# Four attention stages, the rotary projections and a quantised block of a 4-layer decoder rewritten in one change

## The chip, the cores and the metric

The kernel runs on the 8 cores of one Trainium2 chip. Its time is device microseconds of the slowest core, and shorter is better. Each core has five engines that work side by side, each on its own list of instructions: TensorE (PE in the profile, its weight loads PEld), VectorE (DVE), ScalarE (ACT), GpSimd (POOL) and SyncE (SP), which here issues the transfers. They meet through semaphores. Matrix products are written to PSUM, in eight banks of 128 x 512 fp32.

## The reference

A batch of 2 sequences of 512 tokens with 128 channels passes four layers. Each adds an attention, a cross attention to a context of 77 rows and a feed-forward part to `x`, each on a normalised `x`. The parts that the change touches, cut to what is computed:

```python
# layer 0: 16 heads of 8 channels, causal, no output matrix
att = softmax(where(causal, q @ k.T / sqrt(8), -inf)); y = att @ v
# layer 1: 16 heads of 8, relative bias, only the 32 largest scores of a row (and ties)
scores = q @ k.T / sqrt(8) + pos_bias
thresh = top_k(scores, 32)[0][..., -1:]
w = softmax(where(scores >= thresh, scores, -inf)) * head_gates
out = (w @ v) @ Wo.T + bo
# layer 2, an inner transformer of two layers: 16 heads of 64, rotary q and k
h = rmsnorm(x); x = attention(h, h, rope) + x                 # 512 x 512 scores per head
h = rmsnorm(x); x = attention(h, ctx, rope) + x               # 77 columns
x = gelu(rmsnorm(x) @ ff_w1 + ff_b1) @ ff_w2 + ff_b2 + x
# layer 2, feed-forward: bitlinear(h, w, b) = act_quant(rmsnorm(h)) @ weight_quant(w).T + b
h = gelu(bitlinear(layernorm(x), w1, b1)); x = x + bitlinear(h, w2, b2)   # 128 -> 512 -> 128
# layer 3, feed-forward: 8 linear experts, x @ w_in[e].T @ w_out[e].T
```

`act_quant` scales a row by 127 over its largest magnitude (at least 1e-5) and rounds it to whole numbers.

## The kernel before

**Work and stages.** Four cores share one sequence: each of the four runs all layers on the whole sequence, until the last two stages, which it computes for its own 128 rows only. So a core has T = 512 rows in NT = TB = 4 row tiles of P = 128, C = 128 channels, H = 16 heads. Every stage is a function that opens an `nc.Block()` with one list per engine, written out by hand, and ends with `core.end_region()`, at which all engines meet. Loops over steps `i` put the work of different row tiles (units `u`) side by side: TensorE's step `i` issues the scores of one unit and the transposes of the unit LAG steps behind. `then_inc` and `wait_ge` on named signals order the engines; `link`/`mark` order two instructions of one engine.

**Heads of 8.** `stacked_heads` (372) makes q and k in a form with 32 rows per head, split into a high and a low part, and v with 32 columns per head (L399 to L445). `self_attention` (462) runs both the causal and the top-32 attention, 16 heads by 4 row tiles = 64 units of 128 x 512 scores (causal: 128 to 512 columns wide). Causal: TensorE computes scores and adds the diagonal mask (L544, L546); VectorE takes the row maximum (L633); ScalarE the exponential with its row sum (L735); VectorE inverts the sum and divides, for two of four tiles GpSimd does (L668, L673, L620); TensorE transposes four blocks (L559), ScalarE copies them to `e_t` (L767), TensorE multiplies with v for four heads side by side (L574), ScalarE copies (L777), TensorE multiplies with the output matrix (L587) and VectorE adds to `x_sb` (L696). Top-32: TensorE puts the bias (L543) and adds the scores (L544), ScalarE copies them to `s_sb` (L744), and VectorE sorts, for two units at a time:

```python
                    found[u] = mark(nc.vector.max(best[:, u % 4, 0:8], s_sb[:, u % NW, :]))
                for r in range(1, top[2] // 8):
...
                        found[u] = mark(nc.vector.match_replace(
                            work[:, u % 2, :], best[:, u % 4, 8 * (r - 1):8 * r],
...
                        ins = nc.vector.max(best[:, u % 4, 8 * r:8 * r + 8], work[:, u % 2, :])
```

(L643, L647, L658.) Then GpSimd compares the scores with the 32nd value (L610) and multiplies the exponentials (L733) by the result (L612), ScalarE sums (L750) and divides (L756), and transposes, values and output run as above. The last two units are masked by VectorE (L679).

**Projections.** `project` (237) makes q, k and v of the wide attentions. For a rotary product TensorE computes it twice, plain (L280) and with swapped halves (L274); ScalarE copies the plain one (L299), GpSimd multiplies it by the cosines (L314), VectorE the swapped one by the sines (L327) and joins both (L337). VectorE copies v (L350). For the cross attentions the same function also spreads k over masked `keys`.

**Wide self attention.** `paired_self_attention` (801), twice: 8 pairs of heads x 4 row tiles x 2 = 128 units, scores (L843), maximum with mask on VectorE (L910), exponential with sum (L944), division on GpSimd (L900), transposes (L852), copy (L954), values of a pair over four steps (L864), copy (L963), output product per pair (L877, the last with the bias L879), and an addition to `x_sb` after each pair (L927). `paired_context_attention` (1108) does the cross attentions with 77 keys (scores L1148).

**Quantised block.** `normalise` (127), with the products of four of layer 3's experts in it (`beside=expert_products(0)`, L2532, L2539); `bit_feed_forward` (1909) in two regions: scaling and rounding of all four tiles at once (L1931 to L1960), then per tile first product, GELU and squares on ScalarE (L2014, L2021), and after all four tiles one power on GpSimd (L2036), widths (L2088 to L2096), rounding in pairs (L2046 to L2054), transposes, second product, two additions (L2069, L2074). Another `normalise` follows with the other four experts.

**Lines that the rows name besides.** `normalise` starts its block at L143, has a power on GpSimd (L192) and WARM = 3 filler products on TensorE (L210); `make_masks` builds masks on GpSimd during the first heads' projections (L2274). `project` starts its block at L259. L2501 is the block of the small projection ahead of the quantised block.

## Time and profile before

| | |
|---|---|
| time, median of 3 runs | 1280.43 us (1269.56 to 1297.72) |
| the profiled execution's own time | 1271.76 us |
| its span, slowest core | 1270.0 us (the cores 1253.3 to 1270.0) |
| TensorE busy | 1013.1 us, 80%, 4163 products |
| its weight loads | 527.6 us, 42% |
| VectorE busy | 793.9 us, 63%, 2074 instructions |
| ScalarE busy | 617.1 us, 49%, 1325 |
| GpSimd busy | 457.7 us, 36%, 438 |
| DMA | 37.0 MB, mean 29 GB/s |

Busy time is the sum of an engine's instructions; the ends of TensorE's products are modelled. As stages end with a barrier, a share over the whole span says little: the times of the stages (core 4, the slowest) add up. Causal attention 28.4 to 119.4, top-32 attention 193.3 to 526.9, the two wide self attentions 711.4 to 829.6 and 953.3 to 1073.2, their projections 678.6 to 711.4 and 920.4 to 953.3, the cross attentions' projections 835.2 to 856.0 and 1080.0 to 1100.7, the quantised block with both normalisations 1168.1 to 1214.5.

### The profile page before, as it was taken

What the parts mean: (1) busy time and instruction counts of PE and PEld (TensorE: products, weight loads), DVE (VectorE), ACT (ScalarE), POOL (GpSimd) and SP (SyncE); (2) the same over time, 40 slices, a digit from 0 to 9 for tenths busy, and PEclk for the clock granted to TensorE, in tenths of its full rate; (3) what the DMA queues carried; (4) which work ended last, traced back from release to release, by engine and by line L of the source; (5) the groups of instructions that cost most, each with busy time, mean ns of one, the idle gap of its engine ahead of it and who ended that gap; (6) DMA issues with size and microseconds to landing.
All of it is one profiled execution on the core that took longest, in us unless ns stands there. A gap on an engine that the chain in (4) does not pass through costs nothing. (4 is left out here: it accounts for less than half of the span.)

```text
span 1270.0 us, 14202 instructions; the slowest of 8 cores (1253.3 to 1270.0 us)
## 1 busy us (share of the span) xinstructions
PE 1013.1 (80%) x4163; PEld 527.6 (42%) x4163; DVE 793.9 (63%) x2074; ACT 617.1 (49%) x1325; POOL 457.7 (36%) x438
## 2 busy tenths in 40 slices
PE   6998697666677665878978899979899999798456
PEld 2554342322232222454653344447434444465244
DVE  4564568999989999282137744366295442853545
ACT  3674234556656566234322677624337774352221
POOL 4232003566556565151005533353074332621001
PEclk9587795677777776889999999988998998898565
DMA  2300603000000000060001000001110000003000
GB/s 76 120 1 3 231 0 133 1 1 0 0 1 1 1 0 1 7 209 1 1 1 50 1 1 1 1 2 66 36 80 1 2 1 1 1 1 133 0 1 2
DMA packets 8286, 37.02 MB, mean 29 GB/s; under 512 B 913, under 2 KB 1425, under 8 KB 6802
## 3 DMA queue, kind: packets, MB, share of 16 engines
q1 hardware_dynamic: 8210, 36.12, 8.2%
q8 instruction: 34, 0.56, 0.2%
q14 instruction: 42, 0.34, 0.1%
HBM read 36.05 MB, written 0.07 MB: 28 GB/s over the span
## 5 line engine op out<-in xcount | busy, mean ns | idle before, releaser
L559 PE MATMUL bank<-const_sb,e_sb 128*128 128x128 f32 x416 | 91.9, 351 | 104.5 <-ACT e_t L767 98.1
L910 DVE CUSTOM_DVE_ANT_0 w_e<-bank,key_add 128x512 f32<-128x512 f32 x128 | 87.7, 687 | 104.4 <-PE bank L852 99.8
L610 POOL TENSOR_SCALAR s_sb<-s_sb,xn 128x512 f32<-128x512 f32 x62 | 96.8, 1561 | 146.4 <-DVE xn L658 146.4
L900 POOL TENSOR_SCALAR w_e<-w_e,xn 128x512 f32<-128x512 f32 x128 | 88.0, 692 | 131.8 <-DVE xn L918 131.8
L192 POOL TENSOR_TENSOR rstd<-spread,minus_half 128x4 f32<-128x4 f32 (+1 forms) x19 | 18.5, 972 | 320.6 <-DVE spread L161 229.8
L658 DVE MAX8 xn<-work 128x8 f32<-128x512 f32 x192 | 122.3, 677 | 0.0
L559 PEld LDWEIGHTS bank<-const_sb,e_sb 128*128 128x128 f32 x416 | 58.5, 177 | 126.4 <-ACT e_sb L756 112.4
L543 PE MATMUL bank<-arena,const_sb 128*128 128x512 f32 x128 | 97.3, 852 | 2.9 <-PEq L387 2.9
L954 ACT ACTIVATE w_et<-bank 128x512 f32<-128x512 f32 x128 | 76.0, 596 | 47.3 <-PE bank L852 46.5
L944 ACT ACTIVATE w_e<-w_e,xn 128x512 f32<-128x512 f32 x128 | 91.8, 717 | 2.6 <-DVE xn L910 2.6
L744 ACT ACTIVATE s_sb<-bank 128x512 f32<-128x512 f32 x64 | 37.9, 592 | 101.5 <-PE bank L544 101.5
L647 DVE MATCH_REPLACE8 work<-xn,work 128x512 f32<-128x512 f32 x128 | 85.3, 672 | 0.0
L852 PEld LDWEIGHTS bank<-const_sb,w_e 128*128 128x128 f32 x512 | 54.4, 141 | 71.3 <-issue 38.1
L314 POOL TENSOR_TENSOR rope_part<-rope_raw,arena 128x512 f32<-128x512 f32 (+1 forms) x64 | 75.7, 1205 | 20.9 <-ACT rope_raw L299 17.3
L210 PE MATMUL bank<-const_sb 128*128 128x512 f32 x90 | 57.9, 795 | 30.6 <-DMA const_sb<-in_constants 8.3
L612 POOL TENSOR_TENSOR e_sb<-s_sb,e_sb 128x512 f32<-128x512 f32 x62 | 78.9, 1272 | 5.2
L843 PE MATMUL bank<-arena 64*128 64x512 f32 x256 | 74.2, 664 | 5.5 <-DVE xn L910 3.4
L852 PE MATMUL bank<-const_sb,w_e 128*128 128x128 f32 x512 | 76.4, 283 | 0.7 <-ACT w_et L954 0.7
L544 PE MATMUL bank<-k,q 32*128 32x512 f32 (+3 forms) x128 | 71.4, 558 | 2.9 <-PEq L387 2.9
L864 PE MATMUL bank<-w_et,v 128*64 128x512 f32 x256 | 67.7, 615 | 4.9 <-ACT w_et L954 4.9
L544 PEld LDWEIGHTS bank<-k,q 32*128 32x128 f32 x128 | 28.8, 225 | 93.8 <-issue 82.9
L230 ACT ACTIVATE xn_t<-bank 128x256 f32<-128x256 f32 (+1 forms) x12 | 4.4, 366 | 116.0 <-PE bank L215 116.0
(370 smaller groups left out, 2126.6 us busy)
## 6 DMA issues: line engine op xcount, KB each, us to landing
arena<-in_ffn SPq DMA_DIRECT2D x8, 1024.0 KB, 9.8
arena<-in_relative SPq DMA_DIRECT2D x16, 448.0 KB, 12.0
arena<-in_cross SPq DMA_DIRECT2D x8, 896.0 KB, 10.8
arena<-in_self SPq DMA_DIRECT2D x8, 512.0 KB, 7.9
small_sb<-in_early SPq DMA_DIRECT2D x1, 2139.0 KB, 14.2
arena<-in_ffn SPq DMA_DIRECT2D x4, 409.0 KB, 6.7
small_sb<-in_late SPq DMA_DIRECT2D x1, 1504.5 KB, 6.6
arena<-in_first SPq DMA_DIRECT2D x1, 1030.0 KB, 9.9
```

Source lines behind the costliest of these rows:

```text
L543: nc.tensor.matmul(out, top[0], top[1](h, qt), start=True, stop=False)
L544: ins = nc.tensor.matmul(out, q_of(h, qt), k_of(h)[:, :n], start=not top, stop=not causal)
L559: ins = nc.tensor.transpose(t_bank[u % NT2][:, k * P:(k + 1) * P], e_sb[:, u % NE, k * P:(k + 1) * P], ident)
L610: core.pool_chain.link(pool, nc.gpsimd.tensor_scalar(s, s, best[:, u % 4, top[2] - 1:top[2]], None, ALU.is_ge))
L612: nc.gpsimd.tensor_tensor(e, s, e, ALU.mult).then_inc(sig["kept"].sem, sig["kept"].step())
L647: found[u] = mark(nc.vector.match_replace(work[:, u % 2, :], best[:, u % 4, 8 * (r - 1):8 * r], s_sb[:, u % NW, :] if r == 1 else work[:, ...
L658: ins = nc.vector.max(best[:, u % 4, 8 * r:8 * r + 8], work[:, u % 2, :])
L852: ins = nc.tensor.transpose(t_bank[u % NT2][:, c * P:(c + 1) * P], e_sb[:, u % NE, c * P:(c + 1) * P], ident)
L900: nc.gpsimd.tensor_scalar(e, e, rden[:, u:u + 1], 1.0, ALU.mult, ALU.mult).then_inc(sig["norm_rows"].sem, sig["norm_rows"].step())
L910: nc.vector.tensor_tensor_reduce(out=e_sb[:, u % NE, :], in0=s_bank[u % NS][:], in1=key_add, scale=-scale, scalar=3.0e38, op0=ALU.add, op1 ...
L944: nc.scalar.activation(e, e, ACT.Exp, bias=least[:, u:u + 1], scale=-1.0, accum_out=den[:, u:u + 1]).then_inc(sig["exp_done"].sem, sig["ex ...
L954: nc.scalar.activation(e_t[:, (2 * p + h) % NTS, :, qt * P:(qt + 1) * P], t_bank[u % NT2][:].rearrange("p (k q) -> p k q", q=P), ACT.Copy) ...
```

## The change

- **Top-32:** `self_attention` is split into `causal_attention` and `top_attention`. In the latter VectorE runs MAX8 on the copied scores (`first`), then GpSimd compares them with the 8th value into a bfloat16 mask, and TensorE adds mask x -2^111 into the score bank (`bar_first`); MAX8 on the bank (`second`), a second mask with the 16th value, -2^100 (`bar_second`); MAX8 and one MATCH_REPLACE8 (`third`), MAX8 (`fourth`). ScalarE counts, by a Relu with a row sum, how many entries were pushed down, and once per four units VectorE finds from the count and the list where the 32nd value stands (`smallest`). ScalarE makes a mask of the entries below it and shifts the scores, TensorE transposes both into one bank, and the exponential is taken after the transposing. The row sum comes as a ninth column of v, set to 1; the division follows on the transposed output. The v projection moves from `stacked_heads` into the first four steps; the output matrix is applied once at the end, and `head_gates` is multiplied onto it whole.
- **Causal:** a step is one row tile of two heads, tiles in the order 0, 3, 1, 2; no row sums, no divisions of exponentials: v gets its bias and a column of ones by a one-row product in `stacked_heads`. ScalarE copies the transposes of one head, VectorE those of the other. The output is transposed back, divided and added.
- **Wide:** steps of two units, LAG 2 steps instead of 5 units, 8 exponential buffers instead of 6. The output products of all pairs add up in one bank with the bias first; the last pair's values, copies and outputs run in halves; one addition at the end.
- **Projections:** VectorE multiplies both products out of PSUM (`straight`, `swapped`), GpSimd adds, ScalarE takes v. `idle` puts 2 or 4 filler products behind the cross projections.
- **Fillers:** `keep_busy` issues products whose result is not read, in `stacked_heads` (3), in the first steps of the causal, top-32 and context stages.
- **Quantised block:** one region, no `normalise` ahead of it, statistics and scale inside; tiles 0 and 1 are rounded by VectorE in the first half and by GpSimd in the second, GpSimd computes power, limit and scale per tile; the subtraction of the rounding constant goes into ScalarE's copies. The eight expert products stand in TensorE's list between its steps.

```diff
+def keep_busy(core, n, bank):
+    for _ in range(n):
+        core.nc.tensor.matmul(bank[:], core.ident, core.warm, start=True, stop=True)
...
 def project(...):
+            for _ in range(idle):
...
+                keep_busy(core, 1, core.bank[i % NB])
...
+                nc.gpsimd.tensor_tensor(dst, rope[2][:, n % RING, :nd], rope[3][:, n % RING, :nd], ALU.add).then_inc(
+                    sig["rope_done"].sem, sig["rope_done"].step())
...
+                nc.vector.tensor_tensor(rope[2][:, n % RING, :nd], core.bank[i % NB][:, :nd],
                                         rope[0][plain[i][5]][:, :nd], ALU.mult).then_inc(
                     sig["cos_done"].sem, sig["cos_done"].step())
...
 def stacked_heads(...):
+            for n in range(KINDS * GROUPS):
...
+                if which == 2:
+                    ins = nc.tensor.matmul(core.bank[n % RING][:], v_row[0], v_row[1], start=False, stop=True)
...
+            keep_busy(core, 3, core.bank[RING])
...
+def causal_attention(...):
+    order = [[0, 3, 1, 2]] * (PAIRS - 1) + [[3, 2, 1, 0]]
...
+            def scores(i):
...
+                if i >= 2:
+                    pe.wait_ge(sig["exp_done"].sem, sig["exp_done"].at(2 * (i - 1)))
...
+            for i in range(steps):
+                if i + 1 < U:
+                    scores(i + 1)
+                if i < 4:
+                    keep_busy(core, 1, y_bank)
+                if 0 <= i - LAG < U:
+                    turns(i - LAG)
...
+def top_attention(...):
+    NS, NW, NL, NET = 4, 10, 12, 8
+    LATE = 7
...
+            def bar_first(u):
+                pe.wait_ge(sig["first_masked"].sem, sig["first_masked"].at(u + 1))
+                nc.tensor.matmul(s_bank[u % NS][:], barred[0], first_mask[:, u % 2, :], start=False,
+                                 stop=True, skip_group_check=True).then_inc(sig["first_barred"].sem, sig["first_barred"].step())
...
+            for i in range(STEPS):
+                if 0 <= i - 2 < U:
+                    bar_second(i - 2)
+                if i + 1 < U:
+                    place_bias(i + 1)
+                    scores(i + 1)
...
+                    values(b, c)
+                if i < U:
+                    bar_first(i)
...
+                if 0 <= i - LATE < U:
+                    turn(i - LATE)
...
+            def third(u):
+                dve.wait_ge(sig["second_barred"].sem, sig["second_barred"].at(u + 1))
+                link(dve, nc.vector.max(best[:, u % NL, 16:24], s_bank[u % NS][:]))
+                nc.vector.match_replace(work[:, u % 2, :], best[:, u % NL, 16:24], s_bank[u % NS][:], -3.0e38).then_inc(
+                    sig["third_done"].sem, sig["third_done"].step())
...
+            for i in range(STEPS):
+                if i < U:
+                    first(i)
+                if 0 <= i - 1 < U:
+                    second(i - 1)
+                if 0 <= i - 2 < U:
+                    third(i - 2)
+                if 0 <= i - 3 < U:
+                    fourth(i - 3)
+                    if (i - 3) % BATCH == BATCH - 1:
+                        smallest((i - 3) // BATCH)
...
+            def mask_first(u):
...
+                nc.gpsimd.tensor_scalar(first_mask[:, u % 2, :], s_sb[:, u % NW, :], best[:, u % NL, 7:8], None,
+                                        ALU.is_ge).then_inc(
+                    sig["first_masked"].sem, sig["first_masked"].step())
...
+                    number(i - 3)
...
+                    exps(i - LATE - 1)
...
+                    prepare(i - LATE)
...
+                    take_scores(i + 1)
...
 def paired_self_attention(...):
+    NS, NE, NT2, NTS = 4, 8, 2, 4
+    LAG = 2
...
+            for n in range(-1, STEPS + LAG):
+                if n + 1 < STEPS:
+                    scores(2 * n + 2)
+                if n >= LAG:
+                    turn(2 * (n - LAG))
+                    turn(2 * (n - LAG) + 1)
...
+            last_values(0)
+            out(LAST - 1)
+            last_values(1)
+            last_out(0)
+            last_out(1)
...
+            nc.vector.tensor_tensor(held, held, y_bank[:], ALU.add)
...
 def bit_feed_forward(...):
+            multiply_expert(0)
+            multiply_expert(1)
+            for t in range(NT):
+                turn(t)
...
+            for e in range(2, 6):
+                multiply_expert(e)
+            for t in range(NT + 1):
+                if t < NT:
+                    turn_hidden(t)
+                if t < 2:
+                    multiply_expert(6 + t)
+                if t >= 1:
+                    second(t - 1)
...
+                link(pool, nc.gpsimd.tensor_tensor(core.rstd[:, at], core.spread[:, at], core.minus_half[:, at],
+                                                   ALU.pow))
+                link(pool, nc.gpsimd.tensor_scalar(limit2[:, at], core.rstd[:, at], 127.0e5, None, ALU.mult))
...
+                nc.gpsimd.tensor_scalar(scale2[:, at], inverse2[:, at], 127.0, limit2[:, at], ALU.mult,
+                                        ALU.min).then_inc(sig["scaled"].sem, sig["scaled"].step())
...
-        normalise(core, core.x_sb, ident, loads=[(load["late"], 16)], beside=expert_products(0))
...
-        normalise(core, core.x_sb, ident, loads=[(load["late"], 16)], beside=expert_products(1))
+        normalise(core, core.x_sb, ident, loads=[(load["late"], 16)])
```

In `top_attention`, `U` is 64, `BATCH` 4 and `NB` 16.

## Rows read from the trace of the kernel before

**Rows 1.** windows view: one stage each, busy us of each engine
```profile
core 4: us, PE busy (x) PEld busy (x) DVE busy (x) ACT busy (x) POOL busy (x), PEclk, DMA share, GB/s
15.00:28.40 13.40, 10.54 (x24) 4.48 (x24) 8.92 (x12) 9.28 (x16) 11.57 (x10) 0.98 0.00 0
28.40:119.40 91.00, 86.76 (x448) 46.86 (x448) 52.78 (x164) 60.54 (x196) 24.80 (x32) 0.71 0.14 44
179.80:193.30 13.50, 10.54 (x24) 4.48 (x24) 9.26 (x16) 9.28 (x16) 0.00 (x0) 1.00 0.00 0
193.30:526.90 333.60, 228.25 (x616) 90.42 (x616) 297.23 (x712) 189.34 (x385) 175.00 (x124) 0.74 0.03 13
678.60:711.40 32.80, 28.74 (x64) 11.75 (x64) 29.62 (x37) 11.94 (x20) 22.65 (x16) 1.00 0.00 1
711.40:829.60 118.20, 111.45 (x584) 52.65 (x584) 52.60 (x201) 85.69 (x201) 44.01 (x64) 1.00 0.00 1
835.20:856.00 20.80, 14.95 (x52) 7.76 (x52) 19.25 (x35) 7.25 (x17) 16.17 (x17) 0.95 0.00 1
...
1168.10:1214.50 46.40, 26.20 (x120) 21.36 (x120) 24.15 (x73) 9.81 (x21) 5.77 (x6) 0.56 0.00 0
```

**Rows 2.** the costliest groups of the top-32 stage, from the page, part 5
```profile
L610 POOL TENSOR_SCALAR s_sb<-s_sb,xn 128x512 f32<-128x512 f32 x62 | 96.8, 1561 | 146.4 <-DVE xn L658 146.4
...
L658 DVE MAX8 xn<-work 128x8 f32<-128x512 f32 x192 | 122.3, 677 | 0.0
...
L647 DVE MATCH_REPLACE8 work<-xn,work 128x512 f32<-128x512 f32 x128 | 85.3, 672 | 0.0
```

**Rows 3.** timeline, top-32 stage: start us, length us, engine, line, tiles
```profile
198.29 1.29 DVE L643 MAX8 xn<-s_sb 128x8 f32<-128x512 f32 x2 [5.11 <-ACT s_sb L744]
...
301.85 1.26 DVE L643 MAX8 xn<-s_sb 128x8 f32<-128x512 f32 x2
...
508.67 0.75 DVE L679 SCALAR_TENSOR_TENSOR e_sb<-s_sb,xn,e_sb 128x512 f32<-128x512 f32 x1
```

**Rows 4.** timeline: a dear GpSimd compare, and short linked VectorE operations
```profile
15.92 1.94 POOL L2274 TENSOR_SCALAR key_add<-key_add 128x512 f32<-128x512 f32 x1
...
1193.57 0.16 DVE L2092 TENSOR_TENSOR amax<-amax,r 128x4 f32<-128x4 f32 x1 [1.12 <-POOL r L2036]
1193.77 0.17 DVE L2093 TENSOR_SCALAR amax<-amax 128x4 f32<-128x4 f32 x1
```

**Rows 5.** groups of the causal stage by shape: engine, line, tiles, count, mean ns
```profile
L735 ACT ACTIVATION_READ_ACCUMULATOR e_sb<-bank,xn 128x1 f32 x64 | 14.5, 226 | 0.0
...
L633 DVE TENSOR_REDUCE xn<-bank 128x1 f32<-128x512 f32 x16 | 11.0, 687 | 6.8 <-PE bank L546 6.6
```

**Rows 6.** timeline of the first wide self-attention stage
```profile
762.21 1.08 PE L864 MATMUL bank<-w_et,v 128*64 128x512 f32 x4
...
763.22 0.66 PE L852 MATMUL bank<-const_sb,w_e 128*128 128x128 f32 x4
...
820.97 3.65 PE L864 MATMUL bank<-w_et,v 128*64 128x512 f32 x16 [0.69 <-ACT w_et L954]
...
828.76 0.69 DVE L927 TENSOR_TENSOR y_sb<-y_sb,bank 128x512 f32<-128x512 f32 x1 [8.18 <-PE bank L879]
```

**Rows 7.** the rotary lines: duration in ns as min/median/max
```profile
L337 DVE TENSOR_TENSOR arena<-rope_part,rope_swapped x48: 675/740/1794, 683.0 to 1099.4; 128x512 f32<-128x512 f32 x48
...
L314 POOL TENSOR_TENSOR rope_part<-rope_raw,arena x64: 342/1267/2410, 680.8 to 1097.2; 128x512 f32<-128x512 f32 x48, 128x77 f32<-128x77 f32 x16
```

**Rows 8.** timeline: first scores of a context stage; expert products; quantised block
```profile
856.23 5.66 PE L1148 MATMUL bank<-keys,arena 128*128 128x154 f32 x24 [5.74 <-PEq L259]
...
1168.57 6.75 PE L2532 MATMUL bank<-arena 128*128 128x128 f32 x32 [1.18 <-PEq L2501]
...
1176.74 0.69 DVE L1931 TENSOR_TENSOR sq<-xn 128x512 f32<-128x512 f32 x1 [0.52 <-PEq L143]
...
1187.63 0.63 ACT L2021 ACTIVATE sq<-bhid 128x512 f32<-128x512 f32 x1
```

1217 lines of the change are left out of this document (704 added, 513 removed).

## The prediction, made before the kernel after was run

> **What bounds the kernel now.** The page's chain of waits names only the last few instructions, so I read the windows view first, one window per stage. A stage ends with a barrier of all engines, so the stages add, and each is looked at for the engine that fills it [rows 1]. The top-32 attention, 193.3 to 526.9, is 333.6 us, a quarter of the span, and VectorE is busy in 297.2 of them. The two wide attentions (118.2 the first, the second alike) are TensorE's: 111.5 busy. The causal attention takes 91.0 with no engine full but TensorE's modelled 86.8, at a granted clock of 0.71. The rotary projection (32.8, twice) is filled by TensorE 28.7 and VectorE 29.6; the cross projection (20.8, twice) by VectorE 19.3. The quantised block with its two normalisations is 46.4 with TensorE at 0.56, no engine busy for 60% of it: a chain of small steps. The groups view gives durations [rows 2, 5], the timeline what follows what [rows 3, 4, 6, 8], the view by line the spread of one operation [rows 7].
>
> **Top-32 attention.** Now VectorE sorts from 198.29 to 508.67 [rows 3], 310.4 us or 4.85 per row tile: four MAX8, three MATCH_REPLACE8 each with a value load, and small ones. The head and tail around it are 23.2. The change keeps four MAX8 and one MATCH_REPLACE8; two replacements become a compare on GpSimd and a bfloat16 matmul that pushes the found columns down in the bank. Per tile, at steady state:
> VectorE: two MAX8 take 1.26 together though each lasts 0.68 [rows 2, 3], so 0.60 apart, 2.4 for four; the replacement with its load 0.67 plus 0.07, less overlap, 0.7; a wait on its own list 0.1; six small operations per four tiles, 0.20 apart when linked (0.16 and a step to the next [rows 4]), on up to 100 elements, which I round up to 1.6, so 0.4. Together 3.6. Three of these now read PSUM; a 512-element reduction from a bank takes 0.687, a MAX8 from SBUF 0.677 [rows 2, 5], so no surcharge.
> GpSimd: two compares. The same compare takes 1.56 [rows 2]; with 0.1 between, 3.3. Bounds: 1.94 for the dearest 128x512 scalar operation [rows 4] gives 4.1; 0.69, which the 64 of the wide stage average [rows 1], gives 1.6. The operation is the same but for its output type, so I take 1.56.
> ScalarE: five operations per tile before, 189.3/64 = 2.96 [rows 1], and five after: 3.0.
> TensorE at its upper clock: sixteen records of 512 fp32 columns, two heads side by side, take 3.65 [rows 6], so 0.43 per record. Bias two records 0.86; scores one record, at most 0.43, I take 0.33; two bars in bfloat16, 0.21 each (estimate, half an fp32 record); four transposes 0.44 (four in 0.66, with 0.2 of latency [rows 6]); four narrow bfloat16 products 0.2; values, four heads side by side at 128 columns, 0.21. That is 2.5, and four waits at 0.15 (762.21 to 763.22 is 1.01 for 0.86 of work [rows 6]) make 3.1. At the lower clock, 1.2 GHz, a 128-column record takes 0.21 (32 in 6.75 [rows 8]) and not 0.11, all columns twice the time: 5.5.
> So a tile takes 3.75 at 2.4 GHz (VectorE, and 0.15 for hand-overs that just miss, since GpSimd at 3.3 and TensorE at 3.1 follow closely) and 5.5 at 1.2 GHz, where TensorE becomes the bound. The stage is granted 0.74 now, the wide one 1.00 [rows 1]; I take 0.90, a fifth of the time at the lower level: 1/(0.8/3.75 + 0.2/5.5) = 4.0. Head and tail: the first tile needs one score instead of two, the last one two mask round trips of about 2.3 and a longer output chain; I take 22. 22 + 63 x 4.0 = 274: **-60** (all at 2.4 GHz -75; at 4.8 per tile -9).
>
> **Causal attention.** Two heads per step, 32 steps; the row sum comes as a column of V. ScalarE loses 64 accumulator reads of 0.226 [rows 5], VectorE 64 reciprocals and 32 multiplies, GpSimd its 24.8 us [rows 1]; VectorE takes half of the copies. Scores of a step wait for the exponentials two steps before, so two steps cost one loop: scores with the diagonal 0.7, transposes until 1.2, VectorE's copy 0.5, two maxima (0.69 at 512 columns [rows 5], 0.45 at the mean width) and the second exponential: 3.3, or 1.65 a step; 2.1 with TensorE's parts doubled. At a clock near today's 0.71, 1.85. 32 x 1.85 = 59, plus 10 for head, filler matmuls and tail: 69. **-22** (1.65: -28; 2.4: -4).
>
> **Heads' projections.** In the causal layer a row for V's bias adds 8 records of 0.43 to a stage that TensorE's 24 records pace: +3.4, the three filler matmuls behind them lying beside the last stacks. In the top-32 layer 8 records leave (they run in its first four steps), VectorE's 9.3 then paces 13.5: -2.6. **+1**.
>
> **Wide attention.** TensorE's instructions stay the same: per 8 tiles 32 transposes, 4 score pairs, 4 value steps and 8 output records, 11.3 us of columns and some 16 waits of 0.15, 13.7 or 1.72 a tile, and the trace has (820.97 - 711.4)/64 = 1.71 [rows 1, 6]. The new order cannot shorten this. VectorE's eight additions per layer cost nothing now (52.6 busy of 118.2). What goes is tail: the last values begin at 820.97 and the last addition ends at 829.45 [rows 6], 8.5 us for copy, output and bias in series. In halves, two waits of about 1.7 go: -3.5 a layer, **-7** (0 to -14).
>
> **Rotary projections.** VectorE multiplies from PSUM twice per product and GpSimd adds; ScalarE takes V. Self: TensorE's 64 records make 27.5, VectorE 32 products at 0.60 = 19, GpSimd 16 additions of 1.27 [rows 7] = 20: 27.5 + 2.7 = 30.2, -2.6 each, **-5**. VectorE's join takes 0.675 alone and up to 1.79 beside GpSimd, whose product goes from 1.27 to 2.41 [rows 7]. The Trainium skill's "GPSIMD Engine Reference", section Key points, says that GpSimd shares its SBUF interfaces with VectorE and that they contend when a VectorE instruction has two SBUF inputs; the trace agrees, with 0.675 against 1.79. By that rule the new additions, next to VectorE instructions with one operand in PSUM, keep 1.27 and TensorE stays the bound; at the row's 2.41 GpSimd would need 39 and the two layers would lose 12.
> Cross: 20.8, VectorE's. After, TensorE is last: 14.7 plus four fillers of 0.86, 18.8 with the start. The next stage's first 24 score records take 5.66 at the lower clock [rows 8]; warmed they would take 3.1. Together -4.5, less what other fillers cost at the head: -3.5 each, **-7** (+2 to -10). The masked context stage gets the same: **-1**.
>
> **Quantised block.** Its normalisation goes (from about 1168.4 to 1176.7 [rows 8]); scaling, rounding and transposing run tile by tile. New path, each step from its nearest like: statistics 1.5 and power 1.1 (VectorE's wait for one is 1.12 [rows 4]), subtract, maximum (0.69 each [rows 5, 8]) and five linked small steps of 0.2, 2.3; rounding and transposes 2.0, copy and first product 1.0; four tiles at ScalarE's two passes of 0.63 [rows 8], 5.5; GpSimd's three one-column operations per tile behind it until 17.5; last rounding, transposes, copy, product and sum 3: 20.5. The eight expert products (two halves of 6.75 and about as much [rows 8], each now ahead of a transpose) go into TensorE's waits. With a plain normalisation of 6.5, 27: **-19** (-12 if a one-column GpSimd operation costs 1.0).
>
> **Sum.** -60 - 22 + 1 - 7 - 5 - 7 - 1 - 19 = -120. The profiled execution took 1271.8 in all, its span 1270.0; 1152 after. The median shown, 1280.4, is 0.7% above it: 1152 x 1.007 = 1160, and since each term was rounded towards the smaller gain I say 1158. About 2% (26 us) is what a measurement of this kernel tells from no change.
>
> **Rivals.** (A) GpSimd's round trip paces the top-32 stage: each compare sits between a MAX8 and a matmul, and TensorE's queue holds a bar behind the next tile's bias. For it: 3.3 against 3.6, and bars are issued in order. Against: two tiles of slack in the lists. At 4.5 per tile the stage is 305 and the whole 1190. The Trainium skill's "GPSIMD Engine Reference", section Engine selection, would keep elementwise work off GpSimd, about twice as slow on two inputs; 1.27 against 0.675 agrees [rows 7].
> (B) TensorE stays at 1.2 GHz there. For it: 0.74 and 0.71 granted today. Against: more work in less time. 5.5 per tile gives a stage of 368 and, with a causal one of 77, 1263; with half of the excess 1212.
> (C) All stages run at 2.4 GHz and hand-overs are free: -75, -28, -14, -6, -10, -22, +1: 1120.
> (D) Slower than before: the compares with bfloat16 output cost far more than 1.56. They come twice per tile, so the stage is 22 + 63 x 2 x (c + 0.1); to eat the other gains of 60 too it must reach 394, 5.9 per tile, c = 2.85, and for slower by 2% 419, c = 3.05: 1306. No 128x512 GpSimd scalar operation exceeds 1.94 [rows 4].
> (E) The wide order does nothing: +7, within the range.
>
> **Chances.** Forecast 0.62; A 0.15; B 0.09; C 0.10; D 0.02; the rest 0.02. A at its likeliest and C lie inside 1115 to 1205, which leaves B, D and the edges of A out. Faster by over 2% (below 1255): all but D and the worst of B, 0.95; same 0.03; slower 0.02.
>
> **What would show it.** Right: a top-32 stage of 265 to 285 with VectorE over 85% busy and 64 instead of 192 replacements; compares at 1.56; a causal stage near 69; wide stages within 5 of today's; rotary additions at 1.27; cross projections ended by TensorE; under 30 us from the quantised block's start to the state space. Wrong: VectorE waiting for TensorE in the top-32 stage with the clock under 0.8, or GpSimd without idle time there.

## The result and the profile after

The changed kernel takes 1155.24 us (median of 4 runs, 1127.34 to 1224.21), the kernel before 1275.95 (4 runs). The ratio is 0.8864, with a 95% interval of 0.8763 to 0.8966: 11% faster. Its median holds executions in which the cores of one die ran at a lower granted clock than the others (1224.21: 0.83 against 0.94); the ratio leaves these out. Like against like stand the two profiled executions, 1271.8 before and 1127.3 now, spans 1270.0 and 1125.6: **-144**, where the sum of the prediction said -120.

The windows view of the kernel after, one window per stage, answers to [rows 1] (the slowest core, now core 2):

```profile
core 2: us, PE busy (x) PEld busy (x) DVE busy (x) ACT busy (x) POOL busy (x), PEclk, DMA share, GB/s
14.10:32.60 18.50, 18.11 (x38) 6.46 (x38) 8.67 (x12) 9.29 (x16) 10.43 (x10) 1.00 0.00 0
32.60:102.30 69.70, 58.61 (x488) 34.87 (x488) 43.84 (x108) 43.32 (x100) 0.00 (x0) 0.93 0.17 54
...
165.40:176.30 10.90, 9.68 (x22) 4.10 (x22) 8.58 (x13) 6.99 (x12) 0.00 (x0) 1.00 0.01 2
176.30:437.80 261.50, 213.92 (x1374) 110.35 (x1398) 229.45 (x500) 199.51 (x388) 198.40 (x129) 0.95 0.05 17
...
588.70:617.30 28.60, 27.70 (x64) 12.08 (x64) 20.04 (x32) 4.78 (x8) 20.02 (x16) 1.00 0.00 0
617.30:729.20 111.90, 109.65 (x600) 54.06 (x600) 47.45 (x193) 84.53 (x202) 43.68 (x64) 1.00 0.00 1
729.20:733.50 4.30, 3.46 (x10) 1.60 (x10) 2.07 (x12) 1.17 (x3) 1.02 (x1) 1.00 0.01 4
733.50:752.30 18.80, 18.37 (x60) 9.27 (x60) 14.89 (x33) 1.18 (x2) 14.68 (x17) 1.00 0.00 0
...
1044.60:1070.10 25.50, 21.23 (x121) 16.73 (x122) 16.37 (x58) 9.91 (x21) 9.85 (x19) 0.81 0.00 1
```

The same cuts through the trace before give the terms of the sum; both layers of the inner transformer are added:

| part | before | after | change | predicted |
|---|---|---|---|---|
| top-32 attention | 333.6 | 261.5 | -72.1 | -60 |
| causal attention | 91.0 | 69.7 | -21.3 | -22 |
| heads' projections, both | 27.0 | 29.4 | +2.4 | +1 |
| wide self attention, both | 238.0 | 223.8 | -14.2 | -7 |
| the normalisations behind it | 12.6 | 8.6 | -4.0 | 0 |
| rotary self projection, both | 65.7 | 57.3 | -8.4 | -5 |
| cross projection and context stage, both | 127.8 | 119.6 | -8.2 | -7 |
| layer 1's middle (526.9 to 678.7) | 151.8 | 150.9 | -0.9 | -1 |
| quantised block to state space | 46.4 | 25.5 | -20.9 | -19 |
| rest | | | +4.1 | 0 |

The first window starts 0.9 earlier than before, which makes the difference of the spans -144.4. Of the rest, 2.8 lie in layer 0 between the attentions, where this core was granted 0.84 (0.85 before), and 1.3 ahead of the quantised block (0.93, before 1.00). The reader is to see three things. The granted clock rose where it had been low: 0.71 to 0.93 in the causal stage, 0.74 to 0.95 in the top-32 one. GpSimd's column is 198.4 of 261.5 us in the top-32 stage, so it became a nearly full partner of VectorE there (229.5, which is 88%). And the wide stage is 111.9 with TensorE at 109.7 (modelled): TensorE fills it.

In the top-32 stage, part 5 of the page after shows the two compares, against L610 in [rows 2]:

```profile
L959 POOL TENSOR_SCALAR t_first<-t_s,t_best 128x512 bf16<-128x512 f32 x64 | 99.9, 1561 | 54.3 <-PE bank L739 21.4
L968 POOL TENSOR_SCALAR t_second<-t_s,t_best 128x512 bf16<-128x512 f32 x64 | 99.9, 1561 | 0.0
```

The bfloat16 output costs nothing: 1561 ns before and after. The timeline of VectorE after, start and length in us, from the last MAX8 of one tile on (L893 to L902 are the six small instructions, L867 to L886 the next tile):

```profile
290.12 0.68 DVE L886 MAX8 t_best<-t_work 128x8 f32<-128x512 f32 x1
290.72 0.15 DVE L893 TENSOR_SCALAR t_whole<-t_count 128x4 f32<-128x4 f32 x1
...
291.76 0.26 DVE L902 TENSOR_REDUCE t_least<-t_fit 128x4 f32<-128x100 f32 x1
291.94 0.68 DVE L867 MAX8 t_best<-t_s 128x8 f32<-128x512 f32 x1
292.54 0.68 DVE L873 MAX8 t_best<-bank 128x8 f32<-128x512 f32 x1
293.14 0.68 DVE L879 MAX8 t_best<-bank 128x8 f32<-128x512 f32 x1
293.85 0.09 DVE L880 MATCH_VALUE_LOAD t_work<-t_best,bank 128x8 f32 x1
293.93 0.68 DVE L880 MATCH_REPLACE8 t_work<-t_best,bank 128x512 f32<-128x512 f32 x1
294.53 0.68 DVE L886 MAX8 t_best<-t_work 128x8 f32<-128x512 f32 x1
295.13 0.67 DVE L867 MAX8 t_best<-t_s 128x8 f32<-128x512 f32 x1
```

In this stretch VectorE waits for no other engine: 291.94 to 295.13 is 3.19 for a tile, of which five instructions of 512 elements take 0.60 each, from PSUM as from SBUF, and the link with the value load the rest. Three tiles take 3.18 to 3.25 and every fourth 4.46, since 1.22 go to the small instructions (290.72 to 291.94): 14.08 for four, 3.52 each. Over the whole stage the 64 tiles start 3.69 apart on average. The difference is mostly waiting at a few places: VectorE is idle for 12.6 us, in eleven pieces, ahead of its first MAX8 (L867), until ScalarE has copied the scores (L989).

### The profile page after: what moved, and what is told of

Its sections match the earlier page's. It is cut to its first block and busy times, and to the rows that moved or that the text cites. A ratio compares the mean times of both kernels' runs of the same rounds, so it can differ in the third digit from the quotient of the medians.

```text
span 1125.6 us, 15486 instructions; the slowest of 8 cores (1112.9 to 1125.6 us)
## 1 busy us (share of the span) xinstructions
PE 968.6 (86%) x5042; PEld 533.3 (47%) x5067; DVE 670.5 (60%) x1765; ACT 578.6 (51%) x1176; POOL 452.0 (40%) x427
## 5 line engine op out<-in xcount | busy, mean ns | idle before, releaser
L959 POOL TENSOR_SCALAR t_first<-t_s,t_best 128x512 bf16<-128x512 f32 x64 | 99.9, 1561 | 54.3 <-PE bank L739 21.4
L968 POOL TENSOR_SCALAR t_second<-t_s,t_best 128x512 bf16<-128x512 f32 x64 | 99.9, 1561 | 0.0
L721 PE MATMUL bank<-arena,const_sb 128*128 128x512 f32 x128 | 70.5, 634 | 7.1 <-POOL t_second L968 3.9
L322 POOL TENSOR_TENSOR arena<-rope_part,rope_swapped 128x512 f32<-128x512 f32 x48 | 62.3, 1321 | 19.0 <-DVE rope_swapped L345 17.8
L1850 PE MATMUL bank<-xn_t,arena 128*128 128x512 f32 (+1 forms) x98 | 49.5, 628 | 3.5 <-ACT hid L1917 1.8
L1865 PEld LDWEIGHTS bank<-arena,hid 128*128 128x128 f32 (+1 forms) x392 | 46.5, 192 | 12.4 <-issue 5.7
L1865 PE MATMUL bank<-arena,hid 128*128 128x128 f32 (+1 forms) x392 | 48.8, 278 | 3.2 <-DVE hid L1964 1.8
L867 DVE MAX8 t_best<-t_s 128x8 f32<-128x512 f32 x64 | 43.6, 681 | 12.6 <-ACT t_s L989 12.6
L218 PEld LDWEIGHTS bank<-const_sb 128*128 128x128 f32 x96 | 21.3, 237 | 57.5 <-issue 57.5
L989 ACT ACTIVATE t_s<-bank 128x512 f32<-128x512 f32 x64 | 37.6, 588 | 19.8 <-PE bank L727 19.8
```

The source lines that it names most:

```text
L218: nc.tensor.matmul(core.bank[7][:], ident, core.warm, start=True, stop=True)
L322: nc.gpsimd.tensor_tensor(dst, rope[2][:, n % RING, :nd], rope[3][:, n % RING, :nd], ALU.add).then_inc(sig["rope_done"].sem, sig["rope_don ...
L721: nc.tensor.matmul(s_bank[u % NS][:], flip, bias(4 * g + j, qt), start=True, stop=False)
L959: nc.gpsimd.tensor_scalar(first_mask[:, u % 2, :], s_sb[:, u % NW, :], best[:, u % NL, 7:8], None, ALU.is_ge).then_inc(sig["first_masked"] ...
L968: nc.gpsimd.tensor_scalar(second_mask[:, u % 2, :], s_sb[:, u % NW, :], best[:, u % NL, 15:16], None, ALU.is_ge).then_inc(sig["second_mask ...
L1865: ins = nc.tensor.matmul(out, hid[:m, r % 2, c, t * P:(t + 1) * P], down(c), start=c == 0, stop=c == nch - 1 and row is None)
```

## The experiments

Times of stages run from one stage's start to the next one's, on a core whose granted clock stayed up as far as there is one. On such a core the changed kernel has 68.8 in the causal stage, 254.5 in the top-32 stage and 111.9 in a wide one. Over its eight cores the top-32 stage is 254.5 to 261.5, at a granted clock of 0.98 to 0.95.

### Who paces the top-32 stage

**half_compares.** Each compare covers half of the columns; the masks stay zero in the other half, so the selection is not the reference's:

```diff
-nc.gpsimd.tensor_scalar(first_mask[:, u % 2, :], s_sb[:, u % NW, :], best[:, u % NL, 7:8], None,
+nc.gpsimd.tensor_scalar(first_mask[:, u % 2, 0:256], s_sb[:, u % NW, 0:256], best[:, u % NL, 7:8], None,
```

> GpSimd's two compares of a tile cover 256 of the 512 columns, so the selection is not the reference's; all else is as in the changed kernel. There a tile takes 3.18 to 3.25 us at the upper clock, 4.46 in every fourth, with VectorE's instructions back to back and GpSimd's two compares of 1.56 filling 3.12 of it. Theory V, VectorE sets the pace: the compares fall to about 0.8 each, the tile stays at 3.18, the stage at 262 us within 5. Rival G, the round trip through GpSimd sets it: the tile falls to about 2.9 or less, the stage to 240 or less.

**third_compare.** One more compare per tile:

```diff
+core.pool_chain.link(pool, nc.gpsimd.tensor_scalar(unread3[:], s_sb[:, u % NW, :],
+                                                   best[:, u % NL, 15:16], None, ALU.is_ge))
 nc.gpsimd.tensor_scalar(second_mask[:, u % 2, :], s_sb[:, u % NW, :], best[:, u % NL, 15:16], None,
```

> GpSimd repeats the second compare of each tile into a tile that nothing reads, so its work is three compares, 4.7 us and a link, 4.8 per tile; the result is unchanged. Theory V (VectorE paces now, GpSimd is 2% behind it): GpSimd takes over at once, 4.85 per tile, the stage at 22 + 63 x 4.85 = 328 us, about +65. Rival S (the four banks give slack, an extra 1.56 is partly hidden): 4.0 to 4.4 per tile, the stage under 300.

**no_rank.** One copy in place of the six small instructions, which leaves out what they do for ties and early hits:

```diff
-                link(dve, nc.vector.tensor_scalar(whole[:], counted, WHOLE, None, ALU.add))
...
-                nc.vector.tensor_reduce(least[:, at:at + BATCH], fit[:], AXX, ALU.max).then_inc(
+                nc.vector.tensor_copy(least[:, at:at + BATCH], best[:, at:at + BATCH, 31]).then_inc(
```

> The six small VectorE instructions per four tiles that find where the 32nd value stands are replaced by one copy of the last list entry, so ties and early hits are not treated as in the reference. Theory V: every fourth tile loses about 1.1 of its extra 1.27 us, the average at the upper clock goes from 3.52 to 3.24, the stage from 262 to about 245. Rival G, GpSimd's queue paces the whole: its 3.12 per tile is under either figure, so it would leave the fourth tile longer than 3.4 and the stage above 255.

The windows view of the top-32 stage in the three, in this order: half_compares (core 5, then core 2),

```profile
172.10:431.50 259.40, 234.34 (x1398) 117.70 (x1399) 227.94 (x500) 197.65 (x388) 117.56 (x131) 0.85 0.06 17
172.00:427.90 255.90, 219.53 (x1399) 108.23 (x1399) 227.69 (x501) 196.53 (x388) 117.55 (x131) 0.97 0.05 17
```

third_compare (core 3),

```profile
171.80:507.30 335.50, 248.78 (x1398) 123.97 (x1398) 243.18 (x500) 201.97 (x388) 297.66 (x193) 0.84 0.05 13
```

and no_rank (core 1):

```profile
177.00:419.60 242.60, 211.70 (x1398) 107.71 (x1398) 214.94 (x420) 197.78 (x388) 198.40 (x129) 0.98 0.06 18
```

With half the columns GpSimd's work falls from 198 to 118 us and the stage does not get shorter: 255.9 at 0.97, where the changed kernel's cores at 0.97 to 0.98 have 254.5 to 256.1, and 259.5 on cores 4 and 5 at 0.85. The tiles still start 3.18 to 3.19 apart, every fourth 4.40. So VectorE paces. A compare of 256 columns takes 0.92, not the 0.8 that I expected. With a third compare GpSimd takes over at once: 297.7 busy of 335.5. The tiles start 4.84 apart, where theory V said 4.85, and the stage is 74 longer than the 261.5 of the changed kernel's slowest core, for the 65 expected; rival S (slack in the four banks) falls. Without the small instructions every fourth tile takes 3.53 and the stage 242.6 on cores 1 and 2, for 245 expected; that is 12 less than 254.5 at the same clock, not the 17 that the expectation counted from 262. What remains of a tile is 3.12 us of GpSimd beside 3.18 of VectorE: the two are level, and a further cut on VectorE alone would gain 2%.

**spread_rank.** The six instructions stand between the MAX8 of the next tile:

```diff
+                parts = smallest((i - 4) // BATCH) if i >= 4 and (i - 4) % BATCH == BATCH - 1 else [lambda: None] * 4
                 if i < U:
                     first(i)
+                parts[0]()
...
-    LATE = 7
+    LATE = 8
```

> The six small instructions that find the 32nd value are no longer issued one behind the other after the fourth tile, but each between two MAX8 of the next tile, so that no link is waited for; the transposes follow one step later (LATE 8 instead of 7). The result is unchanged. In the changed kernel they take 1.27 us of every fourth tile. Theory V (VectorE paces, half of the 1.27 is waiting for links): 0.5 to 0.7 us less per four tiles, the stage 8 to 10 us shorter, about 252. Rival G (GpSimd's 3.12 per tile and its start behind VectorE leave no room): no change within 3 us. Rival W (each small instruction costs its full length wherever it stands, since it is the instruction's own time and not the link): 0 to 3 us less.

Every fourth tile takes 4.15 instead of 4.46, so 0.31 of the 1.27 was lost by their standing one behind the other, and 0.96 stays. The stage is 252.6 on core 5 (granted 0.98) and 253.6 on core 4 (0.97), against 254.5 and 256.1 at the same clocks: some 2 us, in the range of rival W (0 to 3). That is less than 16 times 0.31. From the first tile to the last it takes 219.5 us on core 5, where core 0 of the changed kernel takes 225.9, and 4.4 of these 6.4 come back in head and tail, which have one step more. My 8 to 10 took the short instructions to be half waiting and the longer tail to be free.

### The fillers

**no_fillers.**

```diff
 def keep_busy(core, n, bank):
-    for _ in range(n):
-        core.nc.tensor.matmul(bank[:], core.ident, core.warm, start=True, stop=True)
+    return
...
-                        zeros=[v[64:P]], spread=(0, keys[:], wide(k[:], H, 1), wide(w["mask8"], KC, 2)), idle=2)
+                        zeros=[v[64:P]], spread=(0, keys[:], wide(k[:], H, 1), wide(w["mask8"], KC, 2)))
```

> All products whose result is not read are taken out (those of keep_busy and the ones behind the cross projections; the three at the head of each normalisation stay); the result is unchanged. Theory D, the clock follows how full TensorE is and the fillers only bridge the heads of stages: the top-32 stage is still granted over 0.9 and stays within 5 us, the heads' projections lose 2 to 4 us of fillers, each context stage starts its scores at the lower clock and is 2 to 4 us longer, the cross projections 2 to 3 shorter; in all 0 to +15 us. Rival F, the fillers hold the clock up through the long stages: top-32 above 290, causal above 77, in all +40 or more. Rival N, they cost more than they give: 5 to 15 us faster.

The ratio to the kernel before is 0.8943 (0.8917 to 0.8969), where the changed kernel has 0.8864 (0.8763 to 0.8966): the intervals overlap, so the times do not show that the fillers are worth anything; the middles are some 10 us apart. The stages say more. On core 4 the 260 us from 175.0 to 435.0, which hold the top-32 stage, read, first in the changed kernel,

```profile
175.00:435.00 260.00, 210.93 (x1375) 109.64 (x1400) 230.53 (x505) 199.58 (x388) 198.44 (x129) 0.96 0.05 17
```

then without fillers:

```profile
175.00:435.00 260.00, 229.76 (x1384) 116.10 (x1383) 229.12 (x496) 198.22 (x387) 198.45 (x129) 0.84 0.05 17
```

On this core the clock is lower and the stage 263.5, 5.3 longer. Most of the lower clock is not the fillers' doing: four cores of this run, core 4 among them, were granted 0.81 for some 140 us of the stage, and so were cores 4 and 5 of half_compares, which has the fillers. The other four cores, 0, 1, 6 and 7, had none of that. They are granted 0.93 and take 260.4 to 262.4, 261.3 in the mean, where the eight cores of the changed kernel take 256.8 in the mean: 34 to 38 us of the stage are at the lower level (1.2 GHz), with fillers 8 to 25. The causal stage is 72.7 in the mean of all cores, for 70.5. So the fillers are worth 4 to 5 us in the top-32 stage and 2 in the causal one, in one execution of each kernel. That is theory D by its size (0 to +15 in all); F (top-32 above 290) and N (faster without them) fall. Two details went against what I expected. The cross projections are not shorter without their fillers: 18.7 and 18.7. And the heads' projections of layer 0 hardly are (18.3, for 18.5). There other work ends as late as the fillers, and they are free. Each context stage of the inner transformer is 0.3 to 1.4 longer.

### The causal stage

**causal_act_copies.** ScalarE copies both heads' transposes:

```diff
 def copy(i):
+                act.wait_ge(sig["turn_done"].sem, sig["turn_done"].at(2 * i + 2))
...
+                nc.scalar.activation(e_t[:, (h + 1) % NTS, 0:n, qt * P:(qt + 1) * P],
+                                     t_bank[1][:, :n * P].rearrange("p (k q) -> p k q", q=P), ACT.Copy).then_inc(
+                    sig["kept"].sem, sig["kept"].step())
```

> In the causal stage ScalarE copies the transposes of both heads, VectorE none; the result is unchanged. The stage takes 69 to 71 us, 32 steps, with VectorE busy 43 and ScalarE 43 of 69. Theory Q, as in the prediction: the loop of two steps runs through scores, transposes, VectorE's copy, two maxima and an exponential, so without the copy in VectorE's queue it loses up to 0.5 us per two steps: up to 8 us less. Rival A: ScalarE's copies (0.3 to 0.6 each) now stand ahead of the next exponentials in its queue, so each step gains about the mean copy of 0.45: 8 to 14 us more. Rival 0: both cancel, within 3 us.

**causal_late_copies.** VectorE keeps its copy, one step later:

```diff
                 if i < U:
                     maxima(i)
-                if 0 <= i - LAG < U:
-                    copy(i - LAG)
+                if 0 <= i - LAG - 1 < U:
+                    copy(i - LAG - 1)
```

> In the causal stage VectorE keeps its copy of the second head's transposes but issues it one step later, behind the maxima of the next step and not ahead of them; the result is unchanged. With the copies on ScalarE the stage went from 68.8 us to 61.6. Theory Q (the copy ahead of the maxima is what lengthened the loop of two steps): the order alone gives as much or more, 57 to 63 us, since ScalarE is not burdened. Rival E (the amount of work on VectorE counts, not its place in the queue): 68 to 70. Rival B (the transposes now wait for their bank, which is freed a step later): 70 or more.

The causal stage in the windows view, first the changed kernel on its least disturbed core,

```profile
32.45:101.28 68.83, 57.50 (x488) 33.90 (x488) 43.84 (x108) 43.36 (x100) 0.00 (x0) 0.95 0.17 55
```

then with the copies on ScalarE,

```profile
30.68:92.31 61.63, 54.87 (x488) 32.81 (x488) 31.80 (x76) 51.81 (x132) 0.00 (x0) 1.00 0.17 61
```

then with the late copies:

```profile
32.33:94.21 61.88, 55.27 (x488) 33.01 (x488) 44.75 (x108) 42.92 (x100) 0.00 (x0) 1.00 0.21 61
```

The late copies leave every engine its work (44.8 and 42.9 busy, as before) and take 7 us away: 61.9 on all eight cores, against 68.7 to 72.9. So the order in VectorE's queue cost it, not the amount. The higher clock is not the reason: from 54 us on both cores shown are granted 1.00, and there 16 steps take 31.4 us in the changed kernel and 27.8 with the late copies, which makes 7.2 for 32 steps. The timeline of VectorE shows how, first in the changed kernel:

```profile
60.43 0.56 DVE L607 COPY arena<-bank 128x384 f32<-128x384 f32 x1 [1.19 <-PE bank L542]
60.91 1.28 DVE L597 TENSOR_REDUCE xn<-bank 128x1 f32<-128x512 f32 x2
62.10 0.28 DVE L607 COPY arena<-bank 128x128 f32<-128x128 f32 x1
62.30 0.74 DVE L597 TENSOR_REDUCE xn<-bank 128x1 f32<-128x256 f32 x2
```

and with the late copies:

```profile
60.78 1.28 DVE L597 TENSOR_REDUCE xn<-bank 128x1 f32<-128x512 f32 x2
61.98 0.55 DVE L607 COPY arena<-bank 128x384 f32<-128x384 f32 x1
62.44 0.75 DVE L597 TENSOR_REDUCE xn<-bank 128x1 f32<-128x256 f32 x2
```

In the first, the copy at 60.43 has waited 1.19 us for TensorE's transposes, and the maxima of 512 columns stand behind it although their scores were there; the next exponentials wait for them, and the next scores for these. In the second there is no wait before any of them. With the copies on ScalarE the stage is as short (61.6 to 61.7 on six cores, 65.0 on two granted 0.92), so both ways out of the loop are worth the same; theory Q holds and E falls.

### The wide stage

**wide_split_turns.** The eight transposes of a step are split again:

```diff
                 if n >= LAG:
                     turn(2 * (n - LAG))
-                    turn(2 * (n - LAG) + 1)
                 if n in value_at:
                     values(*value_at[n])
+                if n >= LAG:
+                    turn(2 * (n - LAG) + 1)
```

> In the wide self attentions the eight transposes of a step are split again, four ahead of the value step and four behind it; all else stays, the result is unchanged. The changed kernel repeats after 13.46 us per pair of heads, the kernel before after 13.94. Theory H (each change from one kind of product to another, with its wait, costs about 0.12, and the pairing saves four of them): back to 13.9 per pair, each wide stage about 4 us longer than 111.9. Rival L (the shorter lag and more buffers did it): no change, 111.9 within 0.5.

**wide_whole_tail.** The last pair runs whole:

```diff
-            last_values(0)
             out(LAST - 1)
-            last_values(1)
-            last_out(0)
-            last_out(1)
+            for c in range(TB):
+                values(LAST, c)
+            out(LAST)
```

> In the wide self attentions the last pair of heads is not cut into halves: its values run whole behind the output of the pair before, then one copy, then the output; all else stays, the result is unchanged. As in the prediction, two waits of about 1.7 come back. Theory T: each wide stage 3 to 3.5 us longer. Rival P (TensorE's columns stay the same and only one copy of 0.6 and a wait return): 0.8 to 1.5 us longer.

A wide stage at a granted clock of 1.00, with split transposes,

```profile
609.37:724.29 114.92, 112.66 (x600) 53.32 (x600) 48.34 (x193) 85.43 (x202) 43.82 (x64) 1.00 0.00 1
```

and with the whole tail:

```profile
612.30:725.60 113.30, 109.67 (x584) 52.87 (x584) 47.46 (x193) 84.38 (x201) 43.69 (x64) 1.00 0.00 1
```

Against 111.9, splitting costs 3.0 and the whole tail 1.4. The kernel before repeated every 13.94 us per pair of heads, the changed one every 13.45, the split one every 13.85: four changes fewer from one kind of product to another, at 0.10 each. The 0.12 of the expectation put all of 13.94 - 13.45 down to them. Together they are 4.4 of the 6.2 by which the first wide stage shrank (118.1 to 111.9); for the 1.8 left I have only candidates, the output sum kept in its bank and the start, and didn't try them one by one. The second wide stage shrank by 8.0 (119.9 to 111.9), since before it was granted 0.97, and the first 1.00.

### The cross projection and the quantised block

**late_spread.**

```diff
-                if spread is not None and i == spread[0] + (4 if rope is not None else 0):
+                if spread is not None and i == spread[0] + (8 if rope is not None else 0):
```

> In the two rotary cross projections VectorE spreads k over the masked keys (2.20 us, two inputs in SBUF) after the last product of q and not among them; the result is unchanged. The stage is 18.7 us and ends with GpSimd's additions, of which the one beside the spreading takes 2.48 us and not 1.27. Theory G (GpSimd's additions end the stage and are late through the spreading): 1 to 2 us shorter in each of the two. Rival T, as in the prediction (TensorE's list ends it): no change, within 0.3. Rival M (the spreading, now last, slows the last additions instead and ends the stage itself): no change or up to 1 us longer.

18.7 on core 3, as in the changed kernel: no gain. The changed kernel's stage ends so:

```profile
743.03 2.20 DVE L370 TENSOR_TENSOR keys<-k,const_sb 128x1232 f32<-128x1232 f32 x1
...
743.88 2.48 POOL L322 TENSOR_TENSOR arena<-rope_part,rope_swapped 128x512 f32<-128x512 f32 x1
...
747.17 4.94 POOL L322 TENSOR_TENSOR arena<-rope_part,rope_swapped 128x512 f32<-128x512 f32 x4 [0.81 <-DVE rope_swapped L345]
```

and with the spreading last:

```profile
738.94 2.20 DVE L370 TENSOR_TENSOR keys<-k,const_sb 128x1232 f32<-128x1232 f32 x1
...
739.79 2.46 POOL L322 TENSOR_TENSOR arena<-rope_part,rope_swapped 128x512 f32<-128x512 f32 x1
```

In the changed kernel GpSimd's last additions end at 752.11 and the fillers at 752.09, in a stage that ends at 752.4. Moved to the end, the spreading slows the last addition in place of a middle one (M), GpSimd is done at 742.25, 0.6 earlier in its stage than before, and the fillers, done at 742.85, keep the end where it was (T). So two engines end this stage together, and theory G, which named one, falls: without the fillers GpSimd holds it, without the delay the fillers do.

**bit_no_experts.**

```diff
-            multiply_expert(0)
-            multiply_expert(1)
...
-            for e in range(2, 6):
-                multiply_expert(e)
...
+            for half in range(2):
+                nc.gpsimd.memset(experts[1](half), 0.0)
```

> The products of the eight linear experts of layer 3 and their copies are left out of the quantised block (the tile they went to is set to zero by GpSimd), so layer 3's experts contribute nothing. From the start of the small projection to the state space it is 29.0 to 31.0 us in the changed kernel. Theory C, as in the prediction (the products lie in TensorE's waits): within 1.0 us. Rival D (the first two, 3.78 us in front of the transposes of the rounded rows, delay them by 0.6 to 1.2, and those between the tiles as much again): 1.5 to 3 us shorter. Rival K (without them TensorE stays at its lower clock longer): no change or longer.

31.2 on core 0 and 30.2 to 31.3 over all, against 29.0 to 31.0: leaving 32 products of the experts out does not shorten the block. The window from its start shows why:

```profile
1032.20:1058.05 25.85, 16.28 (x58) 9.80 (x58) 17.23 (x59) 8.94 (x19) 10.78 (x21) 0.55 0.00 1
```

TensorE is busy 16.3 of 25.9 us and is granted 0.55, where the changed kernel has 0.81 in the same stage with 21.2 busy. The four transposes of a hidden tile take 1.12 here and 0.66 there. It is so on all eight cores: the block alone, without the normalisation behind it, is granted 0.50 to 0.51 and takes 19.9, with the expert products 0.83 to 0.85 and 19.5 to 19.6. So the expert products are not only hidden, they keep the clock up for the block's own products; C holds on the time, by K's mechanism.

### Both edits together

**best.** causal_late_copies and spread_rank in one kernel, their diffs as above.

> The changed kernel with two of the edits above together: in the causal stage VectorE's copies stand behind the maxima of the next step (68.8 to 72.9 us there before, 61.9 with it), and the instructions that find the 32nd value are issued between the MAX8 of the next tile (the top-32 stage 1 to 2 us shorter). The result is unchanged. If the stages add, as every other run showed, the causal stage is again 62 us, the top-32 stage 252 to 254 at the upper clock, and the whole 8 to 12 us shorter than the changed kernel: 1116 to 1122 against 1127 to 1131, a ratio to the kernel before of 0.875 to 0.882. Rival: the shorter causal stage costs granted clock behind it, and the top-32 stage gives 3 us or more back.

1168.58 us (1144.84 to 1206.88, 6 runs) beside 1295.54 for the kernel before on the same chip (1270.28 to 1324.79). That is not shown to be faster than the changed kernel, whose ratio is 0.8864: the medians here give 0.902, and counted as that ratio is, 1154.4 beside 1283.8, they give 0.899. The causal stage is 61.9 on all eight cores, as expected. The top-32 stage is not: 258.2 to 259.7, for 252 to 254 expected, because all eight cores were granted 0.81 for 151 to 157 us of it. By its number that is the rival (3 us or more given back). The shorter causal stage is not needed for it: six cores of late_spread, which has the long one, show the same, 258.1 to 262.9. The rest of the loss lies in stages whose instructions are the same. The windows view of the top-32 stage and of the two wide ones, core 4:

```profile
164.40:423.80 259.40, 230.54 (x1402) 115.61 (x1402) 227.98 (x500) 198.24 (x388) 198.77 (x129) 0.87 0.05 17
603.00:715.00 112.00, 109.65 (x600) 54.05 (x600) 47.01 (x193) 85.11 (x203) 43.78 (x64) 1.00 0.00 1
832.80:965.60 132.80, 131.44 (x600) 63.08 (x601) 46.96 (x193) 86.39 (x202) 43.72 (x64) 0.80 0.00 1
```

The two wide stages are one program, the same 600 products, 20.8 us apart: the mean granted clock is 1.00 in the first and 0.80 in the second, and a window of 80 us inside the second (880 to 960) reads 0.81. It is no property of this kernel alone: the second wide stage took 132.7 on cores 2 and 3 of no_rank and third_compare, 132.8 on five cores of causal_act_copies, and 111.9 on most cores of the changed kernel. The Trainium skill's "TensorE: Matmul & The Clock Gate", section Seeing it yourself, tells of a peak-current limit that holds TensorE at 13/16 of its upper clock, a state beside the other two, while several cores of a die multiply at once; the 0.81 agrees with it. The Trainium skill has the whole die go there; here the cores do it in pairs. In the second wide stage of no_rank, from 870 to 950, core 2 is granted 0.81 and core 0 of the same die 1.00, and the measurement decides. In the profiled executions of the changed kernel and of the kernel before, no core was granted 0.81 at any time. Whether the chips and the hour of the later runs bring it on, or this kernel does, stays open: the kernel before was slower there too (1295.54 against 1275.95), and the changed kernel was not run beside this one. At the same clock the two edits are worth some 7 and 2 us by their own runs; as a whole the version is not shown to be faster.

## Why the prediction was right, and where its steps were not

The forecast was 1158 in a range of 1115 to 1205, the median 1155.2. That nearness is luck: the four executions behind the median took 1127, 1131, 1180 and 1224, and between the profiled ones the kernel gained 144 and not 120. The ratio of 0.886 is better than the 0.904 that 1158 / 1280 means, and nearer to rival C's 1120 (whose terms add up to -154, which is 1126). Direction, order of the terms and most mechanisms held; several sizes did not, and the causal term came out right by errors that cancel.

**Top-32, -72 for -60.** The step "a tile takes 3.75 at 2.4 GHz" is 3.52: VectorE's parts were right (3.6 worked out), but the small instructions take 1.22 per four tiles and not 1.6, and the 0.15 for hand-overs is spread otherwise: zero in the steady stretch, and 12.6 us, 0.20 a tile, at eleven places. "I take 0.90" for the clock was too low, it is 0.95 on this core and up to 0.98 on others. These make (4.0 - 3.69) x 63 = 19.5 us, with 3.69 the mean distance of the 64 tiles; head and tail are 28.8 and not 22, which takes 7 back. VectorE is the bound, GpSimd a hair behind it, compares at 1.561: as said. Rival A falls by half_compares. Rival B's premise, that TensorE stays at the lower clock as before, did not come true. Rival D, the only way to slower, falls by 1561 ns.

**Causal, -21.3 for -22.** The loop of two steps is there, and the two experiments that break it are the best proof of a step in this prediction. The number is luck. The working had 1.65 a step at the upper clock, 1.85 at a clock near 0.71, and 10 for head and tail. The stage was granted 0.93; its 32 steps are 2.02 apart on this core, 1.96 where core 5 is granted 1.00, and head and tail leave 5. So the loop was priced 0.3 too low, and a clock taken too low and a tail taken too long made up for it. The copy was worked out as a price and not read as a fault: the 0.5 in the loop of two steps is 8 us in 32 steps, and the experiments give 7 for it.

**Wide, -14.2 for -7, and -4.0 in the normalisations behind.** Wrong is "the new order cannot shorten this". Four waits fewer per pair of heads give 3.0 a layer, 0.10 each. The price of such a change was read from one row (0.15), and 16 of them were counted before and after. "In halves, two waits of about 1.7 go" is 1.4. Rival E falls. That a TensorE at its upper clock shortens the next stage was seen for the context stage and not for the normalisation: 5.7 and 6.9 before, at a granted 0.70 and 0.57, and 4.3 now, at 1.00. Of the 14.2, 1.8 is the second stage's own clock (0.97 before).

**Rotary self projection, -8.4 for -5.** Bound and engine were right: TensorE 27.7 of 28.6. The step "27.5 + 2.7" charged 2.7 for start and end, which are 0.9. By line, duration in ns as min/median/max, against [rows 7]:

```profile
L345 DVE TENSOR_TENSOR rope_swapped<-bank,arena x64: 228/680/693, 591.8 to 974.4; 128x512 f32<-128x512 f32 x48, 128x77 f32<-128x77 f32 x16
...
L322 POOL TENSOR_TENSOR arena<-rope_part,rope_swapped x48: 1256/1271/2482, 592.6 to 975.9; 128x512 f32<-128x512 f32 x48
```

VectorE's product from PSUM keeps 0.69 at most, where the join of two SBUF tiles went up to 1.79, and GpSimd's addition has a median of 1.271 as forecast. The 2.48 at the top is the one beside the spreading of k, which is a VectorE instruction with two SBUF inputs: the rule of the Trainium skill that the prediction cites ("GPSIMD Engine Reference", Key points) holds on both sides.

**Cross projection and context, -8.2 for -7.** The sum is near, two steps are not. "TensorE is last" is level with GpSimd at best: without fillers the stage is as long. And the projection gives 3.8, the context stage 4.4.

**Heads' projections, +2.4 for +1.** "8 records of 0.43" is too little: the pair of records of the one-row product takes 1.05 and the six around it 0.2 more, so a group of four heads goes from 2.57 to 3.82 and the stage from 13.5 to 18.5.

**Quantised block, -20.9 for -19.** The working came out at 27 with the normalisation, the block takes 25.5. GpSimd's one-column operations take 0.22 to 0.67, so the 1.0 of the cautious bound did not come. No run takes the new path apart, nor the rotary projection's: their gains are read from the two traces alone.

What was to show it: the top-32 stage is 261.5, under the 265 to 285 named; VectorE's 88% is over 85%; the wide stages moved by 6.2 and 8.0, more than the 5 named; the cross projections end with TensorE and GpSimd together. The other signs came as named.

## What to carry to other kernels

Look at what stands ahead of a reduction in a queue: a copy that waits for another engine, put before an instruction that is ready, closes a loop through three engines, and moving it one step costs nothing. Where two engines are level, as VectorE and GpSimd here at 3.18 and 3.12 us a tile, test each by giving and taking: half its work shows whether it has slack, half as much again whether it is next. And on TensorE the order of products has a price of its own, so group what is alike. Where a term of a sum depends on the clock, price the loop at both levels and compare it with the trace at one clock: a stage can come out at the forecast time with both wrong.

## What the runs showed of the hardware

- MAX8 and MATCH_REPLACE8 of 512 columns start 0.60 us apart whether they read SBUF or PSUM.
- A change between kinds of product, with its wait, costs 0.10 us: 13.85 against 13.45 for four.
- Products of another stage, put into a block's waits, cost it no time and keep its clock up: with the expert products the four transposes of a tile take 0.66 and the stage is granted 0.81, without them 1.12 and 0.55.
- Two runs through the same 600 products took 111.9 and 132.8 us, at a mean granted clock of 1.00 and 0.80. Between the two levels there is a granted clock of 0.81, and it comes to pairs of cores: on one die of no_rank cores 2 and 3 had it in the second wide stage, cores 0 and 1 not.
- A GpSimd compare of 256 columns takes 0.92, of 512 columns 1.56: 0.28 of it does not depend on the columns.
